# Four graph layers on one core: layer 2 over one merged edge list or over two lists

## The edit

The sort scatters one record to `rec_d` and one of two words to a list by source (`rec_s`); the rank within the merged list goes, with the matmul and the VectorE reduction that found it. Layer 2 is built twice: a pass over `rec_d` that leaves the joined row (result, log of the weight sum, as a self loop of the next pass) in the second half of a wide row of `big`, and a pass over `rec_s` that reads its own row from there and writes the first half. Rows of `big` have 528 words; the isolated stage stores the second half of its row there, and only the first half in `row2`, whose second half is cleared during the sort. Layers 0 and 3 use `big` in place of the output `x34`.

```diff
@@ build_isolated, SyncE
-                        store(w2, "row2", T.row2, row2[:, w2.slot], ac_["row"])
+                        store(w2, "row2", T.row2[:, 0:ROW2_X], row2[:, w2.slot, :, 0:ROW2_X], ac_["row"])
+                        store(w2, "big", T.big[:, BIG_P:BIG], row2[:, w2.slot, :, ROW2_P:ROW2], ac_["row"])
@@ build_sort, GpSimd
-                        for i, (table, lo, hi, bound) in enumerate(((T.rec_c, W_DST, W_DST + 2, bound_c),
-                                                                    (T.rec_d, 0, REC_X, bound_d),
-                                                                    (T.rec_c, W_SRC, W_SRC + 2, bound_c))):
+                        for i, (table, lo, hi) in enumerate(((T.rec_d, 0, REC_X), (T.rec_s, W_SRC, W_SRC + 2))):
@@ build_sort, TensorE
-                    mm(here[0], dst_row, running[:, c.slot % 2, 0, :], start=True, stop=True)
-                    mm(here[1], dst_row, base[:, 1, :], start=True, stop=False)
-                    mm(here[1], lift[:, :], oh_quot[:, s, 0, :], start=False, stop=True)
-                    mm(here[2], src_row, running[:, c.slot % 2, 1, :], start=True, stop=False)
-                    mm(here[2], lift[:, :], oh_quot[:, s, 1, :], start=False, stop=True).then_inc(looked, 1)
+                    for k in range(2):
+                        mm(here[k], oh_row[:, gr.slot, k, t:GE:GT], running[:, c.slot % 2, k, :], start=True, stop=False)
+                        last = mm(here[k], lift[:, :], oh_quot[:, s, k, :], start=False, stop=True)
+                    last.then_inc(looked, 1)
@@ build_sort, ScalarE
+                for at in range(0, N, 128 * ZR):
...
+                    act.dma_start(T.row2[at:at + rows, ROW2_X:ROW2].rearrange("(p t) c -> p t c", t=ZR), blank[0:lanes, :, :])\
@@ build_sort, VectorE
-                    v.tensor_tensor_reduce(junk[:, c.slot % 2, :], ps_look[0][c.slot % 2][0:LE, 0:NQ],
-                                           oh_quot[:, c.slot % 4, 0, :], 1.0, rank[:, gr.slot, 0, t:t + 1], ALU.mult, ALU.add,
-                                           found[:, t:t + 1]).then_inc(selected, 1)
@@ build_layer0
-        F = Finish(P, nc, g, w, T.row2[:, ROW2_P:ROW2_D], (T.x34[:, 0, :], T.x34[:, 1, :]))
+        F = Finish(P, nc, g, w, T.big[:, BIG_P:BIG_P + 2 * D], (T.big[:, 0:UNIT], T.big[:, UNIT:2 * UNIT]))
@@ build_layer2
-    n = g.EC // CH
+    n = g.ED // CH
+    width = BIG - BIG_P if by_src else BIG
+    own_table = T.big.rearrange("n (k c) -> (n k) c", k=2) if by_src else T.row2
+    into = T.big.rearrange("n (k c) -> (n k) c", k=2) if by_src else T.big
...
-        S = Slots(P, nc, g, w, T.rec_c, 2, n, False)
+        S = Slots(P, nc, g, w, T.rec_s if by_src else T.rec_d[:, 0:2], 2, n, False)
...
-                        S.gather(pool, c, 1, own, T.row2, bound, gathered)
+                        S.gather(pool, c, 1, landing, own_table, bound, gathered)
...
-                        S.scatter(pool, c, out, x34, bound, scattered)
+                        S.scatter(pool, c, own, into, bound, scattered)
...
+                            ac(log_total[:, :, :], total[:, :, :], ACT.Ln).then_inc(ac_["log"], 1)
...
+                            v.scalar_tensor_tensor(joint[:, :, :], self_raw, 0.2, self_raw, ALU.mult, ALU.max)
...
+                            v.scalar_tensor_tensor(joint[:, :, :], top[:, :, :], 0.0, joint[:, :, :], ALU.max, ALU.add)
...
+                            v.tensor_tensor(joint[:, :, :], joint[:, :, :], log_total[:, :, :], ALU.add)
...
+                            v.scalar_tensor_tensor(self_raw, joint[:, :, :], 5.0, joint[:, :, :], ALU.mult, ALU.min)
@@ build_program
-        order = ["iso", "sort", "l0", "l1", "l2", "l3"]
+        order = ["iso", "sort", "l0", "l1", "l2d", "l2s", "l3"]
```

More of the change, by code:

```diff
@@ L31 @@
 PROJ, ROW2, ROW2_P, ROW2_X, ROW2_D = D + 16, 272, 8, 136, 264
+UNIT = D + 4
+BIG, BIG_P = 4 * UNIT, 2 * UNIT
 class Chunk:
@@ L471, in build_isolated @@
         x_loaded = P.sems("x_loaded", R)
-        stored = {k: P.sems("stored_" + k, R) for k in ("x1", "y1", "row2")}
+        stored = {k: P.sems("stored_" + k, R) for k in ("x1", "y1", "row2", "big")}
         pe_ = {k: P.sem("pe_" + k) for k in ("xT", "z", "x2T", "w")}
@@ L508, in store @@
                         sp.wait_ge(sem, c.count())
+                        hold(sp, w)
                         if isinstance(c.i, int) and c.i == n - 1:
@@ L520, in _ @@
                     sp.wait_ge(xs_stored[s], 16 * turns(groups, s, GR))
-                for name in ("x1", "y1", "row2"):
+                for name in ("x1", "y1", "row2", "big"):
                     for s in range(R):
@@ L749, in build_sort @@
         rank = P.sb("rank", [LE, 2, 2, GT])
-        found = P.sb("found", [LE, GT])
         found_a = P.sb("found_a", [LE, 2, 2, GT])
-        at = P.sb("at", [LE, 2, 3, GT], I32)
+        at = P.sb("at", [LE, 2, 2, GT], I32)
         out_d = P.sb("out_d", [LE, 2, GT, REC_X], I32)
         pad = P.sb("pad", [1, REC_X], I32)
-        ps_look = [[P.ps(f"look{k}{s}") for s in range(2)] for k in range(3)]
+        ZR = 16
+        blank = P.sb("blank", [128, ZR, ROW2 - ROW2_X])
+        blanked = P.sem("blanked")
+        ps_look = [[P.ps(f"look{k}{s}") for s in range(2)] for k in range(2)]
         ps_run = [P.ps(f"run{k}") for k in range(2)]
@@ L759, in build_sort @@
         sums_ready, pre_done, base_ready = P.sem("sums_ready"), P.sem("pre_done"), P.sem("base_ready")
-        oh_ready, updated, run_copied, looked, selected, summed = (
-            P.sem(s) for s in ("oh_ready", "updated", "run_copied", "looked", "selected", "summed"))
+        oh_ready, updated, run_copied, looked, summed = (
+            P.sem(s) for s in ("oh_ready", "updated", "run_copied", "looked", "summed"))
         row_ready, row_used, rec_ready = P.sem("row_ready"), P.sem("row_used"), P.sem("rec_ready")
@@ L780, in _ @@
                 n_pads = 0
-                for table, width, slots in ((T.rec_c, 2, g.EC), (T.rec_d, REC_X, g.ED)):
+                for table, width, slots in ((T.rec_s, 2, g.ED), (T.rec_d, REC_X, g.ED)):
                     for row in (0, slots + 1):
@@ L821, in _ @@
                 nc.gpsimd.memset(zeros[:, :], 0.0)
+                nc.gpsimd.memset(blank[:, :, :], 0.0)
                 nc.gpsimd.memset(pad[:, :], 0)
@@ L843, in _ @@
                 nc.gpsimd.memset(zeros[:, 0:1], 0.0).then_inc(made, 1)
-                bound_c, bound_d, bound = pool.to_reg(g.EC + 1), pool.to_reg(g.ED + 1), pool.to_reg(N - 1)
+                bound_e, bound = pool.to_reg(g.ED + 1), pool.to_reg(N - 1)
                 node_vec = A["node_vec"].rearrange("(n a) -> n a", a=1)
@@ L853, in step @@
                     for t in range(GT):
[L854 to L856 removed]
+                        for i, (table, lo, hi) in enumerate(((T.rec_d, 0, REC_X), (T.rec_s, W_SRC, W_SRC + 2))):
                             pool.indirect_dma_start(table, bass.IndirectOffsetOnAxis(ap=at[:, c.slot, i, t:t + 1], axis=0),
[L858 removed]
+                                                    out_d[:, c.slot, t, lo:hi], None, bounds_check=bound_e, oob_is_err=False)\
                                 .then_inc(scattered[c.slot], 16)
@@ L896, in step @@
                     if c.has(2):
-                        pe.wait_ge(selected, c.count(2))
                         pe.wait_ge(summed, c.count(2))
                     here = [ps[c.slot % 2][0:LE, 0:NQ] for ps in ps_look]
-                    dst_row, src_row = (oh_row[:, gr.slot, k, t:GE:GT] for k in range(2))
-                    mm(here[0], dst_row, running[:, c.slot % 2, 0, :], start=True, stop=True)
-                    mm(here[1], dst_row, base[:, 1, :], start=True, stop=False)
-                    mm(here[1], lift[:, :], oh_quot[:, s, 0, :], start=False, stop=True)
-                    mm(here[2], src_row, running[:, c.slot % 2, 1, :], start=True, stop=False)
-                    mm(here[2], lift[:, :], oh_quot[:, s, 1, :], start=False, stop=True).then_inc(looked, 1)
+                    for k in range(2):
+                        mm(here[k], oh_row[:, gr.slot, k, t:GE:GT], running[:, c.slot % 2, k, :], start=True, stop=False)
+                        last = mm(here[k], lift[:, :], oh_quot[:, s, k, :], start=False, stop=True)
+                    last.then_inc(looked, 1)
                 run_chunks(pe, TT, RING, [0], step)
@@ L912, in _ @@
                 ac = nc.scalar.activation
+                act.wait_ge(made, 1)
+                n_blanks = 0
+                for at in range(0, N, 128 * ZR):
+                    rows = min(128 * ZR, N - at)
+                    lanes = rows // ZR
+                    assert rows == lanes * ZR
+                    act.dma_start(T.row2[at:at + rows, ROW2_X:ROW2].rearrange("(p t) c -> p t c", t=ZR), blank[0:lanes, :, :])\
+                       .then_inc(blanked, 16)
+                    n_blanks += 1
                 act.wait_ge(updated, 1)
@@ L940, in _ @@
                 run_chunks(act, TT, RING, [0, 1], step)
```

(92 more changed lines are left out.)

65 lines of the change are left out of this document (33 added, 32 removed).

## The computation

```python
src = concatenate([s0, d0, loop]); dst = concatenate([d0, s0, loop])
proj = (x @ W).reshape(num_nodes, HEADS, OUT_DIM)
scores = leaky_relu(einsum(proj[src], attn_src) + einsum(proj[dst], attn_dst), 0.2)
exp = exp(scores - segment_max(scores, dst)[dst])
attn = exp / segment_sum(exp, dst)[dst]
out = elu(segment_sum(proj[src] * attn[..., None], dst) + bias)
```

## Baseline

| | us |
|---|---|
| median of 3 runs | 5413.01 (5410.77 to 5430.59) |
| the profiled execution | 5414.66 |
| its span in the profile | 5413.0 |
| PE, DVE, ACT, POOL busy | 3901.0, 3808.8, 2837.7, 3650.8 |

### One profiled run, no edit

The page is one execution under the profiler, slowest core; times in us unless marked ns, Lnnn a source line. Parts: engine busy times, 40 slices in busy tenths (PEclk is TensorE's granted clock), DMA queues, the critical chain, the costliest instruction groups (busy, mean ns, idle before and its releaser), DMA issues. The chain is left out here.

```text
span 5413.0 us, 77115 instructions
## 1 busy us (share of the span) xinstructions
PE 3901.0 (72%) x16238; PEld 2635.9 (49%) x16238; DVE 3808.8 (70%) x13605; ACT 2837.7 (52%) x7650; POOL 3650.8 (67%) x3584
## 2 busy tenths in 40 slices
PE   3999867778777999957777455555555553888886
PEld 2777514555543444426666455555555553444443
DVE  3999797667666888855554577777777774777776
ACT  2999604545444666645554344444444443555554
POOL 3655255777774666647776677777777775677775
PEclk9999889998987889877776555555555555888888
DMA  5888501222226777743332333333333332122221
GB/s 86 308 299 299 196 0 48 74 68 74 68 64 190 226 215 217 204 114 81 91 91 75 65 76 76 75 75 76 74 76 75 75 76 53 44 50 47 50 48 33
DMA packets 951715, 572.38 MB, mean 106 GB/s; under 512 B 565280, under 2 KB 821409, under 8 KB 951464
## 3 DMA queue, kind: packets, MB, share of 16 engines
q1 hardware_dynamic: 794656, 333.77, 23.8%
q0 software_dynamic: 131712, 235.73, 14.9%
q10 hardware_dynamic: 25116, 0.60, 0.3%
HBM read 297.61 MB, written 302.68 MB: 111 GB/s over the span
## 5 line engine op out<-in xcount | busy, mean ns | idle before, releaser
L1130 POOL DMA_INDIRECT x<-l_out,l_to x784 | 800.2, 1021 | 310.7 <-issue 231.4
L1833 PE MATMUL l_ps_cols<-l_pick,l_over 128*128 128x4 f32 x784 | 180.8, 301 | 535.8 <-DVE l_y L2002 533.6
L1124 POOL DMA_INDIRECT l_xs<-x,l_of x392 | 404.7, 1032 | 186.9 <-issue 113.2
L857 POOL DMA_INDIRECT rec_c<-sort_out_d,sort_at x392 | 395.6, 1009 | 188.7 <-issue 115.5
L1833 PEld LDWEIGHTS l_ps_cols<-l_pick,l_over 128*128 128x128 f32 x784 | 220.5, 341 | 551.7 <-issue 492.8
L1124 POOL DMA_INDIRECT l_other<-row,l_of x392 | 396.5, 1011 | 129.5 <-issue 118.9
L1124 POOL DMA_INDIRECT l_own<-row,l_of x392 | 391.0, 997 | 119.5 <-issue 118.0
L1124 POOL DMA_INDIRECT l_xd<-y,l_of x196 | 234.8, 1198 | 220.6 <-DVEq L1110 174.9
L927 ACT ACTIVATE sort_running<-sort_run 128x391 f32<-128x391 f32 x390 | 172.4, 494 | 377.5 <-PE sort_run L891 377.5
L536 POOL DMA_INDIRECT iso_xs<-x,w_ends x196 | 199.5, 1018 | 229.1 <-issue 130.4
L1853 PE MATMUL l_ps_step<-l_differ,l_spread_score 128*128 128x128 f32 x784 | 295.7, 481 | 75.8 <-ACT l_spread_score L1877 75.8
(11 more groups left out here) (395 smaller groups left out, 13350.3 us busy)
## 6 DMA issues: line engine op xcount, KB each, us to landing
row<-iso_row SPq DMA_DIRECT2D x98, 544.0 KB, 3.8
l_f_row<-row SPq DMA_DIRECT2D x48, 1024.0 KB, 6.6
x<-l_f_y SPq DMA_DIRECT2D x96, 512.0 KB, 4.7
iso_x_in<-x SPq DMA_DIRECT2D x98, 256.0 KB
x<-iso_x SPq DMA_DIRECT2D x98, 256.0 KB, 2.2
y<-iso_y SPq DMA_DIRECT2D x98, 256.0 KB, 3.0
sort_key_row<-keys SPq DMA_DIRECT2D x98, 256.0 KB, 3.7
l_rec<-rec_d SPq DMA_DIRECT2D x49, 296.0 KB
```

The lines of the kernel that those rows point to most:

```text
L857: pool.indirect_dma_start(table, bass.IndirectOffsetOnAxis(ap=at[:, c.slot, i, t:t + 1], axis=0), out_d[:, c.slot, t, lo:hi], None, bounds ...
L1124: pool.indirect_dma_start(out[:, c.slot, t, :], None, table, bass.IndirectOffsetOnAxis(ap=self.of[:, c.slot, which, t:t + 1], axis=0), bou ...
L1130: pool.indirect_dma_start(table, bass.IndirectOffsetOnAxis(ap=self.to[:, c.slot, t:t + 1], axis=0), rows[:, c.slot, t, :], None, bounds_ch ...
L1833: mm(over_rows[:, t, :], over[:, k, ts], pick[:, :], start=True, stop=True)
```

## Expected

GpSimd's indirect DMA issues were taken to set the pace in the sort and layer 2. The terms -225 + 40 + 65 + 10 gave about -110 us, so 5,305 us, range 5,225 to 5,425.

## Timing with the edit

Faster: a run takes 1.5% less time than it did.

The changed kernel takes 5,331.9 us, median of 4 runs (5,329.6 to 5,341.3), against 5,411.9 for the kernel before (5,410.8 to 5,430.6, 4 runs): a ratio of 0.9847 with an interval of 0.9823 to 0.9872, 80 us less. The profiled execution took 5,333.0 us.

What follows compares the result with a forecast made beforehand.

Steps and rivals of the forecast that it cites:

- The sort comes to 2.8 us a tile and gives back 225 us: Sort's main stretch: one of three GpSimd issues goes, 3.95 us a tile becomes 2.8; 196 tiles give back 225 us.
- A second pass costs an estimate of 40 us; the steady part is the same: Layer 2: steady part stays near 1,540 us; one more boundary, where GpSimd idles, costs 40 us with filling.
- The isolated stage pays 65 us: Isolated stage: larger stores take a chunk from 5.3 to 6.0 us, plus 65 us over 98 chunks.
- The strongest way to end slower: Isolated stage: stores reach only layer 0's 221 GB/s, 8.4 us a chunk, costing 300 us, ending near 5,540; slower overall 0.11.
- Layer 0 and the clearing, 10 us: Layer 0's longer strides and clearing the second half of the rows add perhaps 10 us.

## Looking back

### Why the prediction was right, and which of its sizes were off

The main cause of the 80 us is one indirect DMA issue fewer for each tile of the sort. GpSimd issued three for each tile of 128 edges, 1.3 us each, and waited for other engines for 2.4 us of 350; the change leaves two, and the sort's scattering loop of 196 tiles fell from 795.5 to 639.3 us, 156 us. With the third scatter put back alone, and the smaller compute kept, the loop took 794.9 us and the kernel 5,492.9: the saved matmul and reduction are worth nothing while GpSimd issues three times. With that compute put back and two issues kept, the loop took 668.7 us: the issue gives 127 us by itself, and the smaller compute 29 more on top of it (at a granted clock of 1.00 against 0.92). The cost on the other side is layer 2's second pass, 62 us; the other stages add 13 us between them.

The prediction said 5,305 us (5,225 to 5,425) and faster; the time was 5,331.9. Its mechanism held in the sort and in layer 2, and three of its sizes were off. That the sum came within 30 us is partly luck: the sort gave 69 us less than forecast, the isolated stage cost 59 us less, and the two nearly cancel.

- *The sort comes to 2.8 us a tile and gives back 225 us.* Mis-sized: it came to 3.26 and gave 156. The step took the busy times of GpSimd and TensorE, 2.63 and 2.56 us, and allowed 0.2 us for passing work on. It left out two waits that cost nothing while GpSimd was full: the edges' node numbers (keys) of a group of four tiles are loaded behind SyncE's wait for old scatters, and VectorE ends a group by waiting for ScalarE's sums, while TensorE waits for operands that VectorE makes only afterwards. Both could be seen in the trace before: from 1,000 to 1,350 us VectorE waited 50.0 us for keys and 36.6 for sums. With the keys alone loaded earlier the loop took 596.5 us, with the group finished a tile later alone 637.0, with both 543.6 (the kernel 5,292.9, 5,325.8 and 5,233.3), and then a tile took 2.77 us. So the 2.8 was what the engines could do, and the two waits together cost the loop 96 us, of which at most some 22 (an estimate from TensorE's busy time) can belong to a granted clock that rose with them gone, from 0.92 to 0.99. The single gains, 43 and 2 us, don't add up to it: with the keys loaded earlier the wait for the sums grew from 61.3 to 73.0 us, and with the group finished later the wait for the keys grew from 36.9 to 86.9. One price in the step was misread: 2.56 us counts 566 ns for the matmul that goes, but the trace has 151 records of that length for 76 tiles, two overlapping ones for each matmul. TensorE's busy time fell by 0.64 us a tile (from 273.9 us for 88 tiles, 3.11, to 272.5 for 110, 2.48), so the number came close by luck.
- *A second pass costs an estimate of 40 us; the steady part is the same.* The steady part was the same: 379 and 383 issues in 500 us against 378 to 383 before. Mis-sized: the boundary cost 62 us. The estimate took the pauses that the trace showed at the end of layer 2, 29 us, and 11 for filling. GpSimd's pauses over layer 2 went from 40 to 103 us: the first pass's drain took 23.9 us and the barrier 12.1; the waits while the ring fills, for VectorE's indices, came to 14.9 us in the first pass and 14.3 in the second, against 10.6 in the one pass before; and the last drain took 25.7 us instead of 17.5.
- *The isolated stage pays 65 us: a chunk of 512 nodes stores 256 KB more and goes from 5.3 to 6.0 us, a choice between the stage's own full rate (350 GB/s, 5.3 us) and layer 0's (283 GB/s, 6.5 us).* Mis-sized by ten: it paid 6. The bytes grew as said, but the stage took them up at 342 GB/s, near its own full rate and not halfway to layer 0's. The Trainium skill, in "DMA: Bandwidth & Descriptors" under Specifications, states 512 bytes as the least transfer for the full rate. The trace agrees as far as it goes: with stores in pieces of 544 and 1,056 bytes the stage ran at 342 GB/s with the DMA engines full, and with whole rows of 1,088 bytes it had run at 298, TensorE 99% busy; no run stores pieces of fewer than 512 bytes there.
- *The strongest way to end slower, the isolated stage at 221 GB/s.* It did not happen: the stage ran at 342. Layer 0's rate was no limit of the DMA engines: TensorE is 91% busy there, and the layer took the same time (762.5 and 762.3 us) when the DMA share rose from 0.78 to 0.87.
- *Layer 0 and the clearing, 10 us.* Layer 0 took 762.3 us against 762.5, and the histogram stage, in which the rows are cleared, 1.6 us less. Layer 3, which gathers rows of 528 bytes instead of 512, took 6 us more; no run here takes that apart, and in the profiles of the six kernels with such rows it took 849.5 to 862.6 us, against 845.2 before.

### What to carry to other kernels

Work taken from a full engine is worth its price only down to the next circle of waits, and the busy times of a trace don't show that circle. The waits of the engines behind the full one name the candidates, though they cost nothing yet (here 50.0 and 36.6 us of 350); follow one turn through all engines and loads, and count each wait for an old result as part of the turn. Where one wait takes the other's place, taking away either shows only a part: here 43 and 2 us of the loop, and 96 with both. Splitting a stage into two passes costs a drain, a barrier and a filling of the ring, here 62 us for passes of some 800 us.

### What the runs showed of the hardware

- The mean granted clock of TensorE, between its levels of 0.5 and 1.0 (1.2 and 2.4 GHz), differed between kernels in the same stretch of the sort, 1,000 to 1,350 us: 0.84 with the third scatter back (TensorE busy for 241 us of 350), 0.92 in the changed kernel (272), 0.99 with the keys loaded earlier and the group finished later (306), and 1.00 with the compute put back (298). One record of a look-up matmul (f32, 128x391; two records to a matmul) took 622, 583, 547 and 507 ns in them, in that order. So where the waits of a kernel changed, the length of its matmuls changed too. What set the clock in each, no run shows.
- An indirect DMA cost GpSimd about the same for 8 bytes a row (1,015 ns, the scatters to the list by source) and for 2,112 (1,012 ns, the scatters of layer 2's first pass); with 0.3 us to the next one that is 1.3 us an issue. Other indirect DMAs took up to 1,232 ns (layer 0's gather of `y`, 512 bytes a row). So here the number of issues sets GpSimd's time and not the bytes of a row; why layer 0's took longer no run shows.
